# Three chunks of edges per window of eight nodes, and slot numbers in three rows with gaps, in a graph network kernel

### What does this kernel compute?

```python
def _egnn_conv(x, src, dst, edge_attr, W_msg, W_edge, W_root, b):
    msg = x[src] @ W_msg + edge_attr @ W_edge
    agg = jax.ops.segment_max(msg, dst, num_segments=x.shape[0])
    agg = jnp.where(jnp.isneginf(agg), 0.0, agg)
    return agg + x @ W_root + b
...
def _sage_conv(x, src, dst, W_self, W_neigh, b):
    agg = _mean_agg(x, src, dst, x.shape[0])
    return x @ W_self + agg @ W_neigh + b
...
h = jnp.maximum(_layernorm(x, axis=-1), 0.0)
x = x + _L0_gnn_ref(h, ...)      # two _egnn_conv, leaky_relu after each
h = jnp.maximum(_layernorm(x, axis=-1), 0.0)
x = x + _L1_gnn_ref(h, ...)      # two _sage_conv, relu between
```

### What was edited?

A window takes three chunks (WCH = 3, 384 edges) in place of four (512). So that three are enough, the packed rows of edges begin at every 32nd edge and no longer at every 128th, and a window's first row is found in two steps: a count over row beginnings, a gather of that row, a count inside it (`find_start`), and then the gather of the three rows. Apart from that, the 512 slot numbers from which `hot2_part` makes its one-hots are stored as three rows of 172 with gaps of 2 between them (pitch 174), read as 3 x 172, and written without gaps as 516 values. An unused tile of 1600 values per partition (`past_routed`) is added.

```diff
-WCH = 4
+WCH = 3
...
-EROWS = CHUNKS + WCH
+ALIGN = 32
+PER_ROW = CHUNK // ALIGN
+EROWS = EP // ALIGN + (WCH - 1) * PER_ROW + 1
...
-ROUTE = SLOTS + CPG * P
+THIRD = -(-CPG * P // 12) * 4
+HOT2 = 3 * THIRD
+ROUTE = SLOTS + 3 * (THIRD + 2)
...
-                for b in range(WB):
-                    pool.wait_ge(rows_known, b + 1)
-                    for r in range(WCH):
+                for n in range(WB + 2):
+                    if n < WB:
+                        pool.wait_ge(rows_known, n + 1)
                         pool.indirect_dma_start(
-                            krow[:, b, r, :], None, edges_packed,
-                            bass.IndirectOffsetOnAxis(ap=row_idx[:, b, r:r + 1], axis=0)).then_inc(krow_in[b], 16)
+                            krow[:, n, 0, :], None, edges_packed,
+                            bass.IndirectOffsetOnAxis(ap=row_idx[:, n, 0:1], axis=0)).then_inc(krow_in[n], 16)
+                    if n >= 2:
+                        pool.wait_ge(starts_known, n - 1)
+                        for r in range(WCH):
+                            pool.indirect_dma_start(
+                                krow[:, n - 2, r, :], None, edges_packed,
+                                bass.IndirectOffsetOnAxis(ap=row_idx[:, n - 2, r:r + 1], axis=0)).then_inc(krow_in[n - 2], 16)
...
                     for k in range(CPG):
-                        last = hot_row(i - 1, c, g, k)
-                        if k == CPG - 1:
+                        if k < WCH:
+                            last = hot_row(i - 1, c, g, k)
+                        if k == WCH - 1:
                             last.then_inc(wins_hot, 1)
...
-                ins = nc.vector.tensor_scalar(hot2[:, s, :], route[:, row, SLOTS:ROUTE], node_f[:, s:s + 1], None, ALU.is_equal)
+                ins = nc.vector.tensor_scalar(hot2[:, s, :].rearrange("p (a n) -> p a n", a=3),
+                                              route[:, row, SLOTS:ROUTE].rearrange("p (a n) -> p a n", a=3)[:, :, 0:THIRD],
+                                              node_f[:, s:s + 1], None, ALU.is_equal)
...
-                nc.vector.tensor_copy(slot_rows[:, :], psum[0:TURNS, 6, 0:CPG * P]).then_inc(slots_copied, 1)
+                for a in range(3):
+                    n = min(THIRD, CPG * P - a * THIRD)
+                    nc.vector.memset(slot_rows[:, a, n:], 0.0)
+                    last = nc.vector.tensor_copy(slot_rows[:, a, 0:n], psum[0:TURNS, 6, a * THIRD:a * THIRD + n])
+                last.then_inc(slots_copied, 1)
...
+            def find_start(b):
+
+                at = slice(b, b + 1)
+                dve.wait_ge(krow_in[b], 16)
+                link(nc.vector.tensor_scalar(k_hit[:, 0, :], krow[:, b, 0, CHUNK:2 * CHUNK], win_node_f[:, at], 0.0,
+                                             ALU.is_lt, ALU.add, accum_out=start_n[:, at]))
+                link(nc.vector.scalar_tensor_tensor(row_at[:, 0, at], row_of[:, at], float(CHUNK), start_n[:, at], ALU.mult, ALU.add))
+                link(nc.vector.tensor_copy(start_i[:, at], row_at[:, 0, at]))
+                link(nc.vector.tensor_scalar(start_row[:, at], start_i[:, at], 5, None, ALU.logical_shift_right))
+                nc.vector.tensor_scalar(start_f[:, at], start_row[:, at], float(ALIGN), None, ALU.mult)
+                nc.vector.scalar_tensor_tensor(row_idx[:, b, :], iota_k[:, 0:WCH], float(PER_ROW), start_row[:, at].to_broadcast([P, WCH]),
+                                               ALU.mult, ALU.add).then_inc(starts_known, 1)
```

More of the change, by code:

```diff
@@ L134, in gnn_kernel @@
         row_at = sb("row_at", [P, 2, WB])
+        row_of = sb("row_of", [P, WB])
         row_idx = sb("row_idx", [P, WB, WCH], i32)
+        start_n = sb("start_n", [P, WB])
+        start_i = sb("start_i", [P, WB], i32)
+        start_row = sb("start_row", [P, WB], i32)
+        start_f = sb("start_f", [P, WB])
         agg = sb("agg", [P, B, D])
@@ L188, in gnn_kernel @@
                 rank_hot = sb("rank_hot", [P, 2, 4 * CPG, P], fp16, routing)
-                slot_rows = sb("slot_rows", [TURNS, CPG * P], fp16, routing)
+                slot_rows = sb("slot_rows", [TURNS, 3, THIRD + 2], fp16, routing)
                 rel_rows = sb("rel_rows", [BLOCKS, 4 * QUADS_PER, P], fp16, routing)
@@ L202, in gnn_kernel @@
             k_hit = sb("k_hit", [P, WCH, CHUNK], bf16, edges)
-            iota_i = k_loc[:, :, :].rearrange("p r e -> p (r e)")[:, 0:KEYS + 1]
+            iota_i = krow[:, WB - 1, :, :].rearrange("p r e -> p (r e)")[:, 0:KEYS + 1]
             line = sb("line", [P, CHUNKS + 1], i32, edges)
@@ L207, in gnn_kernel @@
             row_i = row_first[:, :].bitcast(i32)
+            past_routed = sb("past_routed", [P, 1600], scope=edges)
             turns_only = ExitStack()
@@ L217, in gnn_kernel @@
         hot1 = [xs_bytes[:, 0:HOT1], hot1_odd[:, :]]
-        hot2 = xs_bytes[:, HOT1:HOT1 + BLOCKS * CPG * P].rearrange("p (s e) -> p s e", s=BLOCKS)
+        hot2 = xs_bytes[:, HOT1:HOT1 + BLOCKS * HOT2].rearrange("p (s e) -> p s e", s=BLOCKS)
         hparts = [sb(f"hparts{j}", [P, NT, PARTS * D], bf16) for j in range(2)]
@@ L253, in gnn_kernel @@
         rows_known = sem("rows_known")
+        starts_known = sem("starts_known")
         krow_in = [sem(f"krow_in{b}") for b in range(WB)]
@@ L463, in edge_loop_ends @@
                         sp.wait_ge(slots_copied, 1)
-                        sp.dma_start(routes[0:TURNS, SLOTS:ROUTE], slot_rows[:, :]).then_inc(routes_stored, 16)
+                        sp.dma_start(routes[0:TURNS, SLOTS:ROUTE], slot_rows[:, :, :].rearrange("i a n -> i (a n)")).then_inc(routes_stored, 16)
                     if i == QUADS_AT:
@@ L570, in _ @@
             store_table(0)
-            sp.wait_ge(rows_known, WB)
+            sp.wait_ge(starts_known, WB)
             sp.dma_start(row_at[0:P - 1, 1, :], row_at[1:P, 0, :]).then_inc(nexts_in, 16)
@@ L1007, in copy_keys @@
                         o[:, b * P * WCH:(b + 1) * P * WCH].rearrange("p (w r) -> p r w", r=WCH),
-                        ps_keys[bank].rearrange("p (r w) -> p r w", r=WCH))
+                        ps_keys[bank][:, 0:WCH * P].rearrange("p (r w) -> p r w", r=WCH))
                 last.then_inc(keys_copied, 1)
@@ L1712, in edge_loop_ends @@
                             dve.wait_ge(nexts_in, 32)
-                            link(nc.vector.tensor_tensor(bad_w[:, :], row_at[:, 1, :], row_at[:, 0, :], ALU.subtract))
-                            link(nc.vector.tensor_scalar(bad_w[:, :], bad_w[:, :], float(WCH - 1), None, ALU.is_gt))
+                            link(nc.vector.tensor_tensor(bad_w[:, :], row_at[:, 1, :], start_f[:, :], ALU.subtract))
+                            link(nc.vector.tensor_scalar(bad_w[:, :], bad_w[:, :], float(WIN_CAP), None, ALU.is_gt))
                             link(nc.vector.scalar_tensor_tensor(bad_w[:, :], win_node_f[:, :], float(N), bad_w[:, :], ALU.is_lt, ALU.mult))
@@ L1747, in count_by_rows @@
                 link(nc.vector.tensor_scalar(rbase[:, :], rcnt[:, :], -1.0, 0.0, ALU.add, ALU.max))
-                nc.vector.tensor_copy(quot[:, :], rbase[:, :]).then_inc(more_rows_known, 1)
+                nc.vector.tensor_scalar(quot[:, :], rbase[:, :], float(PER_ROW), None, ALU.mult).then_inc(more_rows_known, 1)
                 dve.sem_inc(more_rows_used, 1)
@@ L1752, in count_by_rows @@
                     if r == 0:
-                        dve.wait_ge(krow_in[b], 16 * WCH * (t // (WCH * WB) + 1) + 16 * min(WCH, NT - t))
+                        dve.wait_ge(krow_in[b], 16 * (WCH * (t // (WCH * WB) + 1) + 1) + 16 * min(WCH, NT - t))
                     nc.vector.tensor_scalar(k_hit[:, 0, :], krow[:, b, r, CHUNK:2 * CHUNK], node_f[:, t:t + 1], 0.0,
@@ L1818, in keys @@
                 first = win_node[:, b:b + 1]
-                dve.wait_ge(krow_in[b], 16 * WCH)
+                dve.wait_ge(krow_in[b], 16 * (WCH + 1))
                 nc.vector.tensor_tensor(k_loc[:, :, :], d_part,
@@ L1833, in keys @@
                 dve.sem_inc(keys_made, 1)
-                nc.vector.scalar_tensor_tensor(cnt_w[:, b, :], row_at[:, 0, b:b + 1].to_broadcast([P, WIN]), float(CHUNK),
-                                               cnt_w[:, b, :], ALU.mult, ALU.add).then_inc(cnts_made, 1)
+                nc.vector.tensor_tensor(cnt_w[:, b, :], start_f[:, b:b + 1].to_broadcast([P, WIN]), cnt_w[:, b, :], ALU.add).then_inc(cnts_made, 1)
             dve.sem_inc(stepped, AHEAD)
@@ L1871, in _ @@
                         link(nc.vector.tensor_scalar(row_flag[:, :], row_first[:, :], win_node_f[:, b:b + 1], 0.0, ALU.is_lt, ALU.add,
[L1872 to L1875, removed]
+                                                     accum_out=row_of[:, b:b + 1]))
+                        link(nc.vector.tensor_scalar(row_of[:, b:b + 1], row_of[:, b:b + 1], -1.0, 0.0, ALU.add, ALU.max))
+                        nc.vector.tensor_scalar(row_idx[:, b, 0:1], row_of[:, b:b + 1], float(PER_ROW), None, ALU.mult).then_inc(rows_known, 1)
```

(6 more changed lines are left out.)

### What did one profiled run look like?

The page is one execution under the profiler, slowest core; times in us unless marked ns, Lnnn a source line. Parts: engine busy times, 40 slices in busy tenths (PEclk is TensorE's granted clock), DMA queues, the critical chain, the costliest instruction groups (busy, mean ns, idle before and its releaser), DMA issues.

```text
span 4245.0 us, 116463 instructions
## 1 busy us (share of the span) xinstructions
PE 3696.4 (87%) x32992; PEld 2723.0 (64%) x32992; DVE 3101.0 (73%) x10974; ACT 2365.7 (56%) x6898; POOL 2648.3 (62%) x2692
## 2 busy tenths in 40 slices
PE   5436589999999999958999999999999995999999
PEld 5213366666666766656666666676666665777777
DVE  4878888988888988819898898898898885111111
ACT  3544567767767777726776776677676764000000
POOL 5676777777777777667777777777777765000000
PEclk9666799999999999959999999999999995999999
DMA  4334344455445454434455444545445543766776
GB/s 135 90 102 125 107 151 139 151 160 158 140 150 160 145 159 154 143 102 127 143 153 159 151 149 150 160 144 160 147 145 159 157 146 84 275 240 230 272 275 218
DMA packets 222301, 670.06 MB, mean 158 GB/s; under 512 B 77458, under 2 KB 83873, under 8 KB 202753
## 3 DMA queue, kind: packets, MB, share of 16 engines
q1 hardware_dynamic: 123348, 451.80, 31.0%
q0 software_dynamic: 84992, 132.32, 14.2%
q10 hardware_dynamic: 13612, 82.69, 4.8%
HBM read 419.69 MB, written 246.90 MB: 157 GB/s over the span
## 4 chain that ended last, share of the span: by engine, by line
PE 46%; DVE 14%; issue 13%; DMA 13%; POOL 10%; ACT 2%; DVEq 1%; SPq 0%; ACTq 0%; POOLq 0%
PE psum L1110 14%; PE psum L1179 13%; DMA rows<-table,idx 8%; POOL rows L614 7%; PE psum L1241 6%; PE psum L1169 5%; PE psum L1190 5%; DMA slabs<-new_slab 4%; DVE scanned L1510 3%; DVE win_key L1494 3%; POOL agg L684 2%; PE psum L1086 2%; DVE rank_hot L1671 2%; DVE psum L1501 1%; ACT lo_off L888 1%
## 5 line engine op out<-in xcount | busy, mean ns | idle before, releaser
L614 POOL DMA_INDIRECT rows<-table,idx x2512 | 2481.9, 988 | 858.6 <-issue 714.8
L1494 DVE TENSOR_SCALAR win_key<-iota_k,keyT 128x392 bf16<-128x392 f16 x3200 | 1059.2, 331 | 7.5 <-issue 7.5
L888 ACT ACTIVATE lo_off<-iota_k,loT 128x128 f16<-128x128 f16 x3200 | 1023.5, 396 | 51.7 <-issue 45.1
L1510 DVE SCALAR_TENSOR_TENSOR scanned<-scanned,maskf,psum 128x96 f32<-128x96 f32 x3232 | 985.4, 305 | 5.5
L1241 PE MATMUL psum<-win_key,win_lo 128*128 128x392 bf16 x3200 | 685.6, 338 | 230.9 <-DVE win_key L1494 219.8
L1241 PEld LDWEIGHTS psum<-win_key,win_lo 128*128 128x128 bf16 x3200 | 296.6, 99 | 653.7 <-issue 303.6
L1169 PE MATMUL psum<-w_edge,attr 128*128 128x384 f32 x1620 | 699.0, 520 | 11.9 <-DMA attr<-in_attr_s_dram 10.9
L1179 PE MATMUL psum<-tparts,xs 128*128 128x288 bf16 x4410 | 608.7, 293 | 47.0 <-ACT gone L933 46.3
L1501 DVE TENSOR_TENSOR psum<-rows,psum 128x384 f32<-128x384 f32 x628 | 349.4, 556 | 398.4 <-DMA rows<-table,idx 172.9
L1190 PEld LDWEIGHTS psum<-gone,xs 128*128 128x128 bf16 x12960 | 570.7, 98 | 64.3 <-issue 40.4
L1179 PE MATMUL psum<-tparts,hot_odd 128*128 128x288 bf16 x4508 | 600.4, 287 | 12.5 <-issue 12.5
(11 more groups left out here) (182 smaller groups left out, 1990.0 us busy)
## 6 DMA issues: line engine op xcount, KB each, us to landing
slab<-slabs SPq DMA_DIRECT2D x100, 1568.0 KB, 6.6
scanned_rows<-scanned SPq DMA_DIRECT2D x202, 768.0 KB
slabs<-new_slab ACTq DMA_DIRECT2D x50, 1568.0 KB
route<-routes SPq DMA_DIRECT2D x186, 320.0 KB
attr<-in_attr_s_dram SPq DMA_DIRECT2D x204, 256.0 KB
rows<-table,idx POOLq DMA_INDIRECT x2512, 2.5
table<-msg SPq DMA_DIRECT2D x20, 240.0 KB
out_dram<-xs ACTq DMA_DIRECT2D x9, 240.0 KB
```

Source lines behind the costliest of these rows:

```text
L614: pool.indirect_dma_start(rows[:, g, k, :], None, table, bass.IndirectOffsetOnAxis(ap=idx[:, g, k:k + 1], axis=0)).then_inc(landed(c, g)[0 ...
L888: last = nc.scalar.activation(lo_off[:, r, :], iota_k[:, 0:P], ACT.Abs, bias=loT[:, ds(at + r, 1)], scale=-1.0)
L1494: return nc.vector.tensor_scalar(win_key[:, w % 2, r, :], iota_k[:, 1:], keyT[:, ds(at, 1)], None, ALU.is_equal)
L1510: nc.vector.scalar_tensor_tensor(scanned[:, par, s, :], before, m, ps_e[g][:, k * D:(k + 1) * D], ALU.add, ALU.max).then_inc(stepped, 1)
```

### How long did it take before?

| | |
|---|---|
| time, median of 3 runs (lowest to highest) | 4259.64 us (4254.95 to 4261.79) |
| profiled execution, its own time | 4246.76 us |
| its span | 4245.0 us |
| busy PE, DVE, ACT, POOL | 87%, 73%, 56%, 62% |
| mean granted TensorE clock | 0.929 of full speed |

### What was expected?

TensorE, VectorE and GpSimd share the routed pace, with GpSimd's 15.1 us a turn limiting the gain. Routed turns 90 us, keys about 10, unrouted turns 10, less 15 for starts: about 90 us, so 4170 us, 8 in 10 between 4115 and 4225.

### Did it help?

Run time went down by 2.2%.

The changed kernel takes 4162.6 us (4160.4 to 4165.4, 4 runs) against 4257.3 us (4249.1 to 4261.8, 4 runs): 0.978 of the time before, with a 95% interval of 0.9763 to 0.9797. It is 2.2% faster, about 95 us. The two profiled executions lie 86 us apart by their spans (4245.0 and 4159.1 us), since that of the kernel before took 4246.8 us, less than its median; what follows is read from these two.

What follows compares the result with a forecast made beforehand.

Steps and rivals of the forecast that it cites:

- a pace that TensorE and VectorE share with GpSimd: Routed turns of 15.6 us: TensorE and VectorE fill almost all the rest beside GpSimd's gathers, which need 15.1 us.
- the search for the windows' starts: First node pass: the two-step start with its small VectorE steps takes back some 15 us.
- the keys and unrouted turns: Window keys' counting passes shrink by a quarter, about 10 us; the unrouted turns give perhaps another 10.
- GpSimd's twelve gathers as the floor: Routed turns: twelve gathers, each 982 ns plus about 0.3 us of issue, still need 15.1 us a turn.
- 180 turns times 0.5 us: Routed turns: 180 of them each gain 0.5 us, limited by GpSimd's 15.1 us a turn, together 90 us.
- Slot one-hots at half rate: VectorE in routed turns: three rows halve the 0.29 ns per element rate, six times 0.15 us, 0.9 us a turn.

### Why was the prediction right, and which of its terms were not?

The forecast was 4170 us with a gain of about 90 us; measured were 4162.6 us and about 95 us. The direction and the path, from a pace that TensorE and VectorE share with GpSimd down to GpSimd's, were right. That the sum met the time so well is in part luck: the routed turns brought 22 us less than forecast, the search for the windows' starts cost 15 us less, the keys and unrouted turns brought 5 us more, and some 6 us were lost around the second node pass, for which there was no term.

**The main cause.** A window takes three chunks in place of four, which relieves TensorE and VectorE at once, and the routed turns drop from 15.71 to 15.25 us in the first loop and from 15.64 to 15.32 us in the second, 68 us over 180 turns. Both reliefs are needed. With a fourth product put back on TensorE alone the first loop's turn is 15.59 us and the kernel loses about 36 us; with a fourth one-hot put back on VectorE alone that turn is 15.81 us. The second of these puts back 1.3 us of VectorE's work a turn, about twice what the change took off it net. What ScalarE's relief brings wasn't tried by itself.

**GpSimd's twelve gathers as the floor: right.** The prediction put it at 15.1 us a turn. Gathers and the issue between them are (862.8 + 255.8) / 893 x 12 = 15.03 us a turn of the first loop after the change, and the turn is 15.25 us. Taking another chunk out of every window in the turns, which leaves its edges out of the counts, brought only 0.19 us more there, 15.06 us. The floor isn't quite fixed, as the prediction took it to be: in that stretch the kernel before has (882.8 + 250.7) / 897 x 12 = 15.16 us of gathers and issue, the changed one 15.03 and the one with two chunks 14.8. So 0.13 of the 0.46 us is the floor itself, by gathers of 966 ns in place of 984. With a fourth one-hot back on VectorE they take 968 ns, so the number of key one-hots doesn't explain it, and its cause stays open.

**180 turns times 0.5 us: the size was off.** It assumed that all turns reach the floor. They gained 0.46 and 0.31 us, 68 us in place of 90.

**The keys and the unrouted turns: nearly right.** The prediction gave 10 us to the keys and 10 to the unrouted turns; together they brought 25. SyncE stores the scanned rows once a turn, and the store of turn 8 stands at 261.5 us in place of 276.0, with the first one at the same time, so 14.5 us were gained by the end of the turns in which keys are made. The keys' counting passes (553 ns in place of 686, 56 of them) are 7.4 us of it. Turns 9 to 20 brought 10.4 us. The 80 key one-hots of about 0.33 us that leave VectorE in turns 1 to 20 would be 26 us, but they bring little: with a fourth one-hot put back on VectorE alone the store of turn 8 stands at 261.5 us all the same, and that of the first routed turn 4 us later. In turns 3 to 7 the changed kernel takes 20.2 us a turn, and GpSimd's sixteen gathers with their issue are 19.9 us, so here too it is GpSimd that stops the gain.

**The search for the windows' starts: costs nothing.** It was put at 15 us. Its steps run from 34.8 to 63.6 us, in the first node pass, and the first store of scanned rows stands at 98.9 us, before at 98.8.

**Slot one-hots at half rate: right.** Forecast were 0.15 us more each; measured are 469 ns in place of 352, six times 0.12 us a turn. The shortest ones give the rate: 336 ns for 512 values and 403 for 768 are 0.26 ns a value and 202 ns beside; the 462 ns for 516 in three rows, less 202, are 0.50 ns a value. The Trainium skill, Vector Engine (DVE) Microarchitecture Reference, section 5.1, states that a one-source operation on 16-bit values yields four results a cycle, and two where the outermost dimension is odd and source and destination don't match. The near doubling agrees; the prediction left the second half of that condition out.

**What the three rows are worth: no gain shown.** The prediction named only their price, and the runs found no gain that would stand against it. With the slot numbers in one row again, and VectorE's second loop at the same place of its program, the kernel takes 4143.5 us, 0.9748 of before where the change as a whole has 0.978: about 14 us better, with intervals that just overlap (0.9731 to 0.9765 and 0.9763 to 0.9797), and with shorter turns in both loops (15.18 and 15.17 us in place of 15.25 and 15.32). The gathers took 959 ns in the second loop there and 966 ns in the changed kernel, so the layout doesn't help them. The Trainium skill, SBUF — State Buffer, "Who interferes with whom", says that VectorE in a two-port mode and GpSimd block each other. The spread of the one-hots agrees: in one row they took 336 to 558 ns, in three rows 462 to 478 ns. But if the layout was to spare GpSimd, no gain of it shows in the mean gather here. Whether it would with four chunks to a window wasn't tried, nor was the change without its unused tile.

**What no step had: the place of the loop.** With the gaps taken out alone the kernel took 4189.0 us, 26 us more, though its first loop was faster (15.16 us a turn). VectorE stood about 5.5 us at the head of each iteration of the second loop, 120 us in all between 2000 and 3390 us. Undoing the layout takes five instructions out ahead of that loop; with five put back where they never run, the wait was gone. The changed kernel with 251 such instructions got the same wait and took 4221.0 us: some 60 of its 95 us were gone. The kernel before has 7.5 us of such waits in that stretch and the changed one none, so their comparison is fair; but the measured 2.2% holds for the places where their loops happen to lie. That it is the fetching of instructions is inferred, from the wait standing behind the jump back and moving with the code alone. The Trainium skill, Runtime: NRT & Kernel Launch, "Instruction fetch mechanics", says that an engine's instructions are fetched in blocks of 256, two of which are held, and that a taken branch out of them waits for the fetch; the waits of mostly 2.4 to 3 us behind the jump back agree, and so does that the wait came back 256 instructions on from where it had been. Other distances weren't tried.

### What carries over to other kernels?

When several engines stand near the bound, price the relief of each against the engine that is left (here GpSimd's gathers plus their issue, 15.0 us in a routed turn), and work out that floor for every stage by itself: the unrouted turns, with sixteen gathers, stopped at 20.2 us. Work that leaves an engine isn't time gained; in the unrouted turns, 26 us of key one-hots were worth about 4. When a loop is compared with another build, look for "issue" waits at its head before reading the total; a few instructions in a branch that is never taken can put the loops back in their place, and make the comparison fair. Read a variant by its stretches: the total of the kernel without gaps said that the gaps pay, and its first loop said that they don't.

### What did the runs show of the hardware?

The head of an iteration of VectorE's routed loops costs mostly 2.4 to 3 us. In some builds a second wait follows, of 4.8 to 6.7 us in the two kernels that were also built with their second loop elsewhere. Moving the code by instructions that never run brings or removes it: 4143.5 against 4189.0 us, and 4162.6 against 4221.0 us. The second loop grows by less than the waits, 0.48 and 0.72 us a turn where the waits are 1.4 us a turn. Where the second wait stands, the clock granted to TensorE in the second loop is 0.95, in place of 0.98 and 0.99 in the same kernels without it.

A slot one-hot of 16-bit values took 352 ns for 512 of them in one row, and 469 ns for 516 in three rows with gaps.
